# Expert stage of a transformer kernel: token numbers and weights of a step taken out of its rows before, not after, the scaling of an earlier step's results

## The chip, the cores and the metric

The kernel runs on one core of a Trainium2 chip. The metric is the device time of one execution of the whole program in microseconds (us); lower is better. The core's engines are TensorE (PE, matrix products; PEld is its loading of weights), VectorE (DVE), ScalarE (ACT), GpSimd (POOL) and SyncE (SP, which issues most DMAs). Each runs its own list of instructions in order, and they wait for one another by semaphores.

## What is computed

A tokenizer stage, four text-transformer layers, an additive-attention stage and a mixture of experts. Only the last is touched by the change. Of 3072 tokens (rows of 256 numbers) each goes to two of eight experts; an expert takes up to 960 rows, sends them through two matrix products with a GELU between, and the results, times each token's weight for that expert, are added back to the tokens:

```python
def _moe_forward(x, w_g, c_fc, c_proj):
    ...
    logits = xf @ w_g
    topv, topi = jax.lax.top_k(logits, TOP_K)
    ...
    exp_batches = jnp.einsum('nec,nd->ecd', sec_mask, xf)
    h = jax.nn.gelu(jnp.einsum('ecd,edh->ech', exp_batches, c_fc), approximate=False)
    exp_out = jnp.einsum('ech,ehd->ecd', h, c_proj)
    out = jnp.einsum('nec,ecd->nd', cb, exp_out)
```

## The kernel before

The function `expert_phase` works in 16 steps, n = 0 to 15; step n is one half (480 rows) of expert n//2. The rows of each expert have been gathered in memory beforehand (`dispatched`). Each row carries, behind its 256 numbers, the number of its token and its weights. A step's rows come into one of two slots (n % 2) of the tile `shared`, called `XE` in the code, as 4 groups of 120 rows; the step's results (`YO`) lie in two slots of the same tile.

Every matrix product is made of three: both operands are split into a high and a low part, and hi x hi, hi x lo and lo x hi are summed.

What each engine does for a step, by the names of the code:

- SP: `rows_in(n)` (line 1672) loads the step's rows into its slot. It waits until the rows of step n-2, which were there, have been transposed (`xe_tr`) and until their token numbers and weights have been taken out (`meta_done`). Behind it in SP's list, `weights_raw` loads 1 MB of an expert's raw weights into `w_raw`: for odd n from 3 on the first matrix of expert (n-1)/2 (line 1678), for even n from 4 on the second matrix of expert (n-2)/2 (line 1680). These wait, besides, for the split of the weights that lay there before (`fc_lo`, `pj_lo`).
- PE: `columns(n)` transposes the rows (line 1716, 8 matmuls), `up(n)` makes the first product (line 1730, 48 matmuls, in 8 parts m that go through four PSUM banks), `down(n)` the second (line 1745, 96 matmuls, in 4 groups t of 24, in two PSUM banks by turns, so that group 2 waits until the result of group 0 has been read).
- ACT: for each m the GELU (line 1780) and its high part (line 1782); after every second m one quarter of the high part of the raw weights that are to be used by a later step (line 1772, `weight_hi`). The first quarter waits for the DMA of those weights. Step n splits the weights whose load stands in SP's list behind `rows_in(n+2)`.
- DVE: `split_gelu(n)` makes the low parts of the GELU (line 1833) and of the weights (line 1827); `columns_out(n)` copies the transposed rows out of PSUM as high and low parts (lines 1816 and 1819); `rows_out(n)` scales the four groups of results by the weights into `YO` (line 1799); `meta(n)` is four small instructions (lines 1805 to 1809, 120 x 4 numbers each) that take the weights and the token numbers out of the slot of rows into the tiles `weight_of` and `token_of`, in slot n % 4 of each, and then signal `meta_done`.
- POOL: for each of the four groups an indirect DMA that adds the 120 results to their tokens in memory (line 1705). Each waits for its group of `rows_out` and for the DMA before it.

The order is written by hand. Before the loop, PE does `columns(0)`, `up(0)`, `columns(1)`; DVE does `columns_out`, `meta` for steps 0 and 1 with `split_gelu(0)` between. Iteration n of the loop is `up(n+1)`, `columns(n+2)`, `down(n)` on PE, and `split_gelu(n+1)`, `columns_out(n+2)`, `rows_out(n)`, `meta(n+2)` on DVE. ACT goes through the steps by itself. So `rows_in(n+4)`, and the raw weights that stand behind it, are held until iteration n's `meta(n+2)`, and those weights are first wanted by ACT in `up(n+2)`, which is the first work of the next iteration on PE. The raw weights of the last expert's second matrix stand behind the last rows together with those of its first.

Of the kernel before, what the change touches and what calls it, by code (L numbers as in the profile page):

```python
# [5 lines left out]
I32 = mybir.dt.int32  # L6
# [5 lines left out]
ALU = mybir.AluOpType  # L12
# [4 lines left out]
D = 256  # L17
# [11 lines left out]
CT = 120  # L29
# [168 lines left out]
def tok_phase(s, made):  # L198
# [8 lines left out]
    wraw = sb("tok_wraw", [F, 3, F])  # L207
    WT = sb("tok_wt", [F + 1, HT, 4 * F])
    wb = sb("tok_wbias", [P, 2, L_TOK])
# [21 lines left out]
    with blk:  # L231
        @blk.sync
        def _(sp):
            def batch_in(t):
                if t >= 2:
                    sp.wait_ge(g["proj_done"], START + 2 * t - 2)
                sp.dma_start(X1[0:F, t % 2, :], x[t]).then_inc(g[f"x_loaded{t % 2}"], 16)
# [3 lines left out]
            for i, n in enumerate(("L0_tok_Wq_b", "L0_tok_Wk_b", "L0_tok_Wv_b")):  # L241
                sp.dma_start(WT[F:F + 1, :, i * F:(i + 1) * F], a[n].rearrange("(o h n) -> o h n", o=1, h=1).to_broadcast([1, HT, F])).then_inc(g["tb_load"], 16)
            sp.dma_start(WT[F:F + 1, :, 3 * F:], a["L0_tok_out_b"].rearrange("(o h n) -> o h n", o=1, n=F)).then_inc(g["tb_load"], 16)
            batch_in(0)
# [22 lines left out]
        def _(pe):  # L267
            def project(t, lt):
# [4 lines left out]
                for h in range(HT):  # L273
                    last = nc.tensor.matmul(ps[:, 2 * lt + h // 2, (h % 2) * 256:(h % 2) * 256 + 256],
                                            xv[:, h, lt * P:(lt + 1) * P], WT[:, h, :], start=True, stop=True)
                last.then_inc(g["proj_done"], 1)
# [83 lines left out]
        def _(dve):  # L360
# [42 lines left out]
            for h in range(HT):  # L403
                nc.vector.tensor_copy(WT[0:F, h, 0:3 * F], ps[0:F, 0, 0:3 * F]).then_inc(g["tw_ready"], 1)
            nc.vector.tensor_copy(WT[0:F, :, 3 * F:], ident[0:F, None, 0:F].to_broadcast([F, HT, F])).then_inc(g["tw_ready"], 1)
            dve.wait_ge(g["tw_tr"], START + 2)
# [572 lines left out]
C_TOK, C_IDX, C_W0, C_W1 = D, D + 1, D + 2, D + 3  # L979
# [646 lines left out]
def expert_phase(s, made):  # L1626
# [5 lines left out]
    g = made  # L1632
    nc, a, K, ident, Hs, ps, sb = s["nc"], s["a"], s["K"], s["ident"], s["Hs"], s["ps"], s["sb"]
    TH = CTN // 2
# [6 lines left out]
    G4 = sb("gelu_raw", [P, 4, HALF])  # L1641
    GH = [sb(f"gelu_{x}", [P, 2, MC, HALF], F32R) for x in ("hi", "lo")]
    YO = s["shared"][0:CT, 2 * TH * ROW:2 * TH * (ROW + D)].rearrange("p (h t d) -> p h t d", h=2, t=TH)
    TI = sb("token_of", [CT, 4, TH], I32)
    WT = sb("weight_of", [CT, 4, 3, TH])
    PAIRS = ((0, 0), (0, 1), (1, 0))
    xd = s["xd"][0:SLOTS, :].rearrange("(s t p) d -> s p t d", t=TH, p=CT)
    FCB = (2, 3, 4, 7)
    STEPS = 2 * E
# [3 lines left out]
    def piece(n, i):  # L1653
        if n % 2 == 1 and (n + 1) // 2 < E:
            x, to, which = (n + 1) // 2, FC, 0
        elif n % 2 == 0 and n >= 2:
            x, to, which = n // 2, PJ, 1
        else:
            return None
        cols = slice(i * PW, (i + 1) * PW)  # L1660
        hi, lo = (v[:].rearrange("p c n -> p (c n)")[:, cols] for v in to[x % 2])
        return x, which, WS[:, which, cols], hi, lo

    blk = nc.Block()
    with blk:
# [30 lines left out]
        @blk.gpsimd  # L1696
        def _(pool):
            for n in range(STEPS):
                for t in range(TH):
                    pool.wait_ge(g["ye_done"], START + n * TH + t + 1)  # L1700
                    if t > 0:
                        pool.wait_ge(g[f"sw_added{n % 2}"], 16 * (TH * (n // 2) + t))
                    elif n > 0:
                        pool.wait_ge(g[f"sw_added{1 - n % 2}"], 16 * TH * ((n + 1) // 2))
                    pool.indirect_dma_start(out=s["acc"], out_offset=bass.IndirectOffsetOnAxis(ap=TI[:, n % 4, t:t + 1], axis=0),  # L1705
                                            in_=YO[:, n % 2, t, :], in_offset=None, compute_op=ALU.add).then_inc(g[f"sw_added{n % 2}"], 16)

        @blk.tensor
# [82 lines left out]
        @blk.vector  # L1791
        def _(dve):
            def rows_out(n):
                h = n % 2
                if n >= 2:
                    dve.wait_ge(g[f"sw_added{h}"], 16 * TH * (n // 2))
                for t in range(TH):
                    dve.wait_ge(g["down_mm"], START + n * TH + t + 1)
                    nc.vector.tensor_scalar(out=YO[:, h, t, :], in0=ps[0:CT, 5 + t % 2, 0:D], scalar1=WT[:, n % 4, 2, t:t + 1], scalar2=None, op0=ALU.mult).then_inc(g["ye_done"], 1)  # L1799

            def meta(n):
                h, e = n % 2, n // 2
                col = XE[:, h, :, :]
                index = float(E - e)
                nc.vector.scalar_tensor_tensor(out=WT[:, n % 4, 0, :], in0=col[:, :, C_IDX], scalar=index, in1=col[:, :, C_W0], op0=ALU.is_equal, op1=ALU.mult)
                nc.vector.scalar_tensor_tensor(out=WT[:, n % 4, 1, :], in0=col[:, :, C_IDX], scalar=index, in1=col[:, :, C_W1], op0=ALU.not_equal, op1=ALU.mult)
                nc.vector.tensor_copy(TI[:, n % 4, :], col[:, :, C_TOK].bitcast(I32)).then_inc(g["meta_eq"], 1)
                dve.wait_ge(g["meta_eq"], START + n + 1)
                nc.vector.tensor_tensor(out=WT[:, n % 4, 2, :], in0=WT[:, n % 4, 0, :], in1=WT[:, n % 4, 1, :], op=ALU.add).then_inc(g["meta_done"], 1)

            def columns_out(n):
                h = n % 2
                dve.wait_ge(g["fc_mm"], START + n * MC - MC)
                for c in range(DC):
                    dve.wait_ge(g["xe_tr"], START + 2 * n + (c + 1))
                    nc.vector.tensor_copy(XT[0][:, h, c, :], ps[:, c, 0:HALF]).then_inc(g["xt_hi"], 1)  # L1816
                for c in range(DC):
                    dve.wait_ge(g["xt_hi"], START + 2 * n + (c + 1))
                    nc.vector.tensor_tensor(out=XT[1][:, h, c, :], in0=ps[:, c, 0:HALF], in1=XT[0][:, h, c, :].bitcast(F32), op=ALU.subtract).then_inc(g["xt_done"], 1)  # L1819

            def weight_lo(n, i):
                made = piece(n, i)
                if made is None:
                    return
                x, which, raw, hi, lo = made
                dve.wait_ge(g[("fc_hi", "pj_hi")[which]], START + PIECES * (x - 1) + i + 1)
                nc.vector.tensor_tensor(out=lo, in0=raw, in1=hi.bitcast(F32), op=ALU.subtract).then_inc(g[("fc_lo", "pj_lo")[which]], 1)

            def split_gelu(n):
                dve.wait_ge(g["down_mm"], START + n * TH - TH)  # L1830
                for m in range(MC):
                    dve.wait_ge(g["g_hi"], START + n * MC + m + 1)
                    nc.vector.tensor_tensor(out=GH[1][:, n % 2, m, :], in0=G4[:, m % 4, :], in1=GH[0][:, n % 2, m, :].bitcast(F32), op=ALU.subtract).then_inc(g["g_split"], 1)  # L1833
                    if m % 2 == 1:
                        weight_lo(n, m // 2)

            columns_out(0)
            meta(0)
            split_gelu(0)
            columns_out(1)  # L1840
            meta(1)
            for n in range(STEPS):
                if n + 1 < STEPS:
                    split_gelu(n + 1)
                if n + 2 < STEPS:
                    columns_out(n + 2)
                rows_out(n)
                if n + 2 < STEPS:
                    meta(n + 2)


def _constants():
# [52 lines left out]
```

## Time and profile before

| | us |
|---|---|
| median of 3 runs (range) | 1546.35 (1544.58 to 1547.54) |
| profiled execution, its own time | 1546.5 |
| its span from the first to the last instruction | 1544.5 |
| PE busy | 1295.7 (84%) |
| DVE busy | 779.6 (50%) |
| ACT busy | 513.2 (33%) |
| POOL busy | 245.7 (16%) |

The profile is that of one execution. A page of it gives busy times, the chain of work that ended last (followed back from the last instruction), and the costliest groups of instructions. The trace behind it can be asked for who waited for whom, for single instructions in order of time, and for busy times and PE's granted clock in a stretch. The expert stage runs from about 1075 us to the end of the span; the loop's first `down` starts near 1113 us and the last one ends at about 1514 us. A profile's busy share is a mean over stages with different limits, so what follows is read within this stage.

### The profile page before, as it was taken

The numbers are of one execution on the slowest core, as the hardware profiler recorded it, in microseconds if no ns is written. First come the engines' busy times: TensorE is split into PE (matmuls) and PEld (weight loads), VectorE is DVE, ScalarE is ACT, GpSimd is POOL, SyncE is SP. The second block draws the span as 40 slices with busy tenths as digits, with TensorE's granted clock in tenths as the row PEclk, the third lists the DMA queues.
The fourth block names the chain that finished last, engine by engine and source line by source line (L and its number), as shares of the span: only waits on it lengthen the run. The fifth ranks groups of instructions, "written<-read, shape, count | busy, mean of one in ns | idle before, by whom it ended". The sixth has DMA issues, their size and how long they took to land. (4 is left out here: it accounts for less than half of the span.)

```text
span 1544.5 us, 19305 instructions
## 1 busy us (share of the span) xinstructions
PE 1295.7 (84%) x7198; PEld 913.7 (59%) x7198; DVE 779.6 (50%) x1935; ACT 513.2 (33%) x1121; POOL 245.7 (16%) x248
## 2 busy tenths in 40 slices
PE   5885789999999999998689898851888988989992
PEld 3663456565656575655435455431787878878892
DVE  2785455665747474745634545551534435444440
ACT  1110334334343424342124443310534335343430
POOL 2000000110101010101100022224022222222222
PEclk9886689999999999999879998965899999989996
DMA  3062000003000300000140001112134242342314
GB/s 90 22 203 53 1 1 1 1 1 100 1 1 2 99 1 1 1 1 0 55 210 12 21 35 42 39 41 88 53 66 94 57 100 57 69 91 57 87 24 101
DMA packets 57724, 76.39 MB, mean 49 GB/s; under 512 B 11360, under 2 KB 51552, under 8 KB 57056
## 3 DMA queue, kind: packets, MB, share of 16 engines
q1 hardware_dynamic: 44080, 57.94, 12.4%
q0 software_dynamic: 11904, 15.31, 5.8%
q10 hardware_dynamic: 1648, 1.90, 0.4%
q8 instruction: 58, 0.95, 0.3%
q14 instruction: 34, 0.28, 0.1%
HBM read 49.62 MB, written 28.66 MB: 51 GB/s over the span
## 5 line engine op out<-in xcount | busy, mean ns | idle before, releaser
L1705 POOL DMA_INDIRECT mixed_rows<-shared,token_of x64 | 103.0, 1610 | 358.4 <-DVE shared L1799 187.3
L1745 PE MATMUL banks<-w_proj_hi,gelu_hi 128*120 128x256 f32 x512 | 147.6, 288 | 10.2 <-DVE shared L1799 10.2
L1745 PE MATMUL banks<-w_proj_hi,gelu_lo 128*120 128x256 f32 x512 | 145.3, 284 | 0.0
L1745 PE MATMUL banks<-w_proj_lo,gelu_hi 128*120 128x256 f32 x512 | 145.3, 284 | 0.0
L869 DVE TENSOR_REDUCE neg_max<-banks 128x8 f32<-128x1024 f32 x64 | 78.2, 1222 | 132.1 <-PE banks L572 132.1
L1730 PE MATMUL banks<-x_expertT_hi,w_fc_hi 128*128 128x480 f32 x256 | 106.4, 416 | 34.5 <-ACT gelu_raw L1780 29.1
L630 PE MATMUL banks<-h1T,w 128*128 128x512 f32 x256 | 126.7, 626 | 0.5 <-ACT h1T L776 0.5
L1780 ACT ACTIVATE gelu_raw<-banks 128x480 f32<-128x480 f32 x128 | 71.6, 559 | 164.7 <-issue 156.7
L1833 DVE TENSOR_TENSOR gelu_lo<-gelu_raw,gelu_hi 128x480 fp32r<-128x480 f32 x128 | 84.3, 658 | 83.3 <-ACT gelu_hi L1782 83.3
L641 PE MATMUL banks<-w,ff1T 128*128 128x256 f32 x512 | 121.4, 384 | 0.8 <-ACT ff1T L782 0.8
L641 PEld LDWEIGHTS banks<-w,ff1T 128*128 128x128 f32 x512 | 94.5, 190 | 17.8 <-issue 4.6
L1730 PE MATMUL banks<-x_expertT_hi,w_fc_lo 128*128 128x480 f32 x256 | 103.8, 406 | 0.0
L1730 PE MATMUL banks<-x_expertT_lo,w_fc_hi 128*128 128x480 f32 x256 | 103.7, 405 | 0.0
L1745 PEld LDWEIGHTS banks<-w_proj_hi,gelu_hi 128*120 128x120 f32 x512 | 95.1, 186 | 12.7 <-DVE shared L1799 12.7
L1179 PE MATMUL banks<-shared,a_gT 128*128 128x512 f32 x192 | 101.4, 653 | 0.0
L772 ACT ACTIVATE probsT<-banks 128x512 f32<-128x512 f32 x128 | 69.5, 595 | 88.1 <-PE banks L590 88.1
L1745 PEld LDWEIGHTS banks<-w_proj_lo,gelu_hi 128*120 128x120 f32 x512 | 95.2, 186 | 0.0
L1745 PEld LDWEIGHTS banks<-w_proj_hi,gelu_lo 128*120 128x120 f32 x512 | 95.1, 186 | 0.0
L586 PE MATMUL banks<-qT_masked,kT 32*128 32x256 f32 x512 | 84.7, 421 | 9.7 <-ACT shiftT L764 9.7
L572 PE MATMUL banks<-kT_masked,qT 32*128 32x256 f32 x512 | 77.4, 422 | 13.2 <-ACT qT_masked L757 13.2
L1730 PEld LDWEIGHTS banks<-x_expertT_hi,w_fc_hi 128*128 128x128 f32 x256 | 52.4, 205 | 47.7 <-ACT gelu_raw L1780 34.0
L1782 ACT ACTIVATE gelu_hi<-gelu_raw 128x480 fp32r<-128x480 f32 x128 | 77.5, 605 | 4.1
(236 smaller groups left out, 2308.4 us busy)
## 6 DMA issues: line engine op xcount, KB each, us to landing
w<-in_L_txt_W SPq DMA_DIRECT2D x8, 1024.0 KB, 7.8
w_raw<-in_L_ffn_c_fc SPq DMA_DIRECT2D x8, 1024.0 KB, 7.5
w_raw<-in_L_ffn_c_proj SPq DMA_DIRECT2D x8, 1024.0 KB, 7.7
dispatched<-zero_rows SPq DMA_DIRECT2D x4, 1950.0 KB, 12.6
shared<-dispatched SPq DMA_DIRECT2D x16, 487.5 KB, 5.3
mixed_rows<-hidden SPq DMA_DIRECT2D x24, 128.0 KB, 1.8
tok_x<-in_x SPq DMA_DIRECT2D x8, 256.0 KB, 3.6
out<-mixed_rows SPq DMA_DIRECT2D x2, 768.0 KB, 7.4
```

Of the source, the lines that this page charges most:

```text
L572: last = nc.tensor.matmul(ps[:, BA + x, c * 256:(c + 1) * 256], QT[r:r + 32, c, j * P:(j + 1) * P], K2[r:r + 32, c, j, :, :].rearrange("p ...
L586: nc.tensor.matmul(ps[:, BB + x, c * 256:(c + 1) * 256], KT[r:r + 32, c, j * P:(j + 1) * P], Q2[r:r + 32, c, j, :, :].rearrange("p e l -> ...
L630: last = nc.tensor.matmul(ps[:, BD[m % 2], :], w_of(t)["w1"][:, c, m * P:(m + 1) * P], h1T[:, c, :], start=(c == 0), stop=(c == DC - 1))
L641: last = nc.tensor.matmul(ps[:, BD[j % 2], 0:D], F1T[:, m, j * P:(j + 1) * P], w_of(t)["w2"][:, m, :], start=(m == 0), stop=(m == MC - 1))
L869: ch.link(nc.vector.tensor_reduce(out=NM[:], in_=ps[:, BA:BA + 2, :].rearrange("p b (i l) -> p (b i) l", i=4), op=ALU.max, axis=AX.X, nega ...
L1179: last = nc.tensor.matmul(ps[:, bank, :], GT[:, j, c, :], W[:, c, 2 * i:2 * i + 2, :].rearrange("p i n -> p (i n)"), start=False, stop=(c ...
L1705: pool.indirect_dma_start(out=s["acc"], out_offset=bass.IndirectOffsetOnAxis(ap=TI[:, n % 4, t:t + 1], axis=0), in_=YO[:, n % 2, t, :], in ...
L1730: last = nc.tensor.matmul(ps[:, FCB[m % 4], 0:HALF], FC[e % 2][x][:, c, m * P:(m + 1) * P], XT[y][:, h, c, :], start=((c, x, y) == (0, 0, ...
L1745: last = nc.tensor.matmul(ps[0:CT, 5 + t % 2, 0:D], GH[x][:, h, m, t * CT:(t + 1) * CT], PJ[e % 2][y][:, m, :], start=((m, x, y) == (0, 0, ...
L1780: nc.scalar.activation(G4[:, m % 4, :], ps[:, FCB[m % 4], 0:HALF], ACT.Gelu).then_inc(g["gelu_done"], 1)
L1782: nc.scalar.activation(GH[0][:, h, m, :], G4[:, m % 4, :], ACT.Copy).then_inc(g["g_hi"], 1)
L1833: nc.vector.tensor_tensor(out=GH[1][:, n % 2, m, :], in0=G4[:, m % 4, :], in1=GH[0][:, n % 2, m, :].bitcast(F32), op=ALU.subtract).then_in ...
```

## The change

`meta(n + 2)` moves in front of `rows_out(n)`, directly behind `columns_out(n + 2)`. Before, `rows_out(n)` first waited until POOL's DMAs of step n-2 had ended, and with four slots step n+2 writes where step n-2 was read; now `meta(n+2)` runs ahead of that wait, so both tiles get eight slots in place of four. No instruction is added or dropped, and no size of a transfer changes.

```diff
-    TI = sb("token_of", [CT, 4, TH], I32)
-    WT = sb("weight_of", [CT, 4, 3, TH])
+    RING = 8
+    TI = sb("token_of", [CT, RING, TH], I32)
+    WT = sb("weight_of", [CT, RING, 3, TH])
...
-                    nc.vector.tensor_scalar(out=YO[:, h, t, :], in0=ps[0:CT, 5 + t % 2, 0:D], scalar1=WT[:, n % 4, 2, t:t + 1], scalar2=None, op0=ALU.mult).then_inc(g["ye_done"], 1)
+                    nc.vector.tensor_scalar(out=YO[:, h, t, :], in0=ps[0:CT, 5 + t % 2, 0:D], scalar1=WT[:, n % RING, 2, t:t + 1], scalar2=None, op0=ALU.mult).then_inc(g["ye_done"], 1)
...
                     columns_out(n + 2)
+                    meta(n + 2)
                 rows_out(n)
-                if n + 2 < STEPS:
-                    meta(n + 2)
```

The other lines of the difference put `n % RING` in place of `n % 4`, in `meta` and in POOL's indirect DMA. The names in the rows below are a line of the code, an operation, and the tile written <- the tiles read, with their size.

DVE in the middle of the loop, one iteration's end and the next one's beginning, before:

```order
L1827 TENSOR_TENSOR w_proj_lo<-w_raw,w_proj_hi 128x512
L1816 CAST x_expertT_hi<-banks 128x480 x2
L1819 TENSOR_TENSOR x_expertT_lo<-banks,x_expertT_hi 128x480 x2
L1799 TENSOR_SCALAR shared<-banks,weight_of 120x256 x4
L1805 SCALAR_TENSOR_TENSOR weight_of<-shared 120x4
L1806 SCALAR_TENSOR_TENSOR weight_of<-shared 120x4
L1807 COPY token_of<-shared 120x4
L1809 TENSOR_TENSOR weight_of<-weight_of 120x4
L1833 TENSOR_TENSOR gelu_lo<-gelu_raw,gelu_hi 128x480 x2
```

DVE at the same place after the change (the lines of the stage's engines have numbers one higher):

```order
L1828 TENSOR_TENSOR w_proj_lo<-w_raw,w_proj_hi 128x512
L1817 CAST x_expertT_hi<-banks 128x480 x2
L1820 TENSOR_TENSOR x_expertT_lo<-banks,x_expertT_hi 128x480 x2
L1806 SCALAR_TENSOR_TENSOR weight_of<-shared 120x4
L1807 SCALAR_TENSOR_TENSOR weight_of<-shared 120x4
L1808 COPY token_of<-shared 120x4
L1810 TENSOR_TENSOR weight_of<-weight_of 120x4
L1800 TENSOR_SCALAR shared<-banks,weight_of 120x256 x4
L1834 TENSOR_TENSOR gelu_lo<-gelu_raw,gelu_hi 128x480 x2
```

The four small instructions of lines 1805 to 1809 have passed the four scalings of line 1799, each of which waits for its group of PE's `down`. This is so in all 14 iterations that have a step n+2.

SP's list in the same part of the loop, with the semaphores that each DMA waits for, before:

```order
L1672 DMA shared<-dispatched 120x4x260 [waits meta_done,xe_tr]
L1678 DMA w_raw<-in_L_ffn_c_fc 128x2x1024 [waits fc_lo]
L1672 DMA shared<-dispatched 120x4x260 [waits meta_done,xe_tr]
L1680 DMA w_raw<-in_L_ffn_c_proj 128x8x256 [waits pj_lo]
L1672 DMA shared<-dispatched 120x4x260 [waits meta_done,xe_tr]
L1678 DMA w_raw<-in_L_ffn_c_fc 128x2x1024 [waits fc_lo]
```

Nothing moves in SP's list; what moves is the place on DVE from which `meta_done` is signalled.

## Rows read from the trace of the kernel before

**Rows 1.** The page's chain of work that ended last, shares of the span by line.

```profile
PE banks L1745 7%; PE banks L1730 3%; DMA w_raw<-in_L_ffn_c_proj 3%; DMA w_raw<-in_L_ffn_c_fc 3%; ACT gelu_raw L1780 2%; DMA mixed_rows<-shared,token_of 2%; DVE x_expertT_hi L1816 1%; DVE shared L1799 1%; DVE x_expertT_lo L1819 1%; ACT gelu_hi L1782 1%; ACT w_fc_hi L1772 0%; ACT w_proj_hi L1772 0%; DVE gelu_lo L1833 0%; PE banks L1716 0%; DMA shared<-dispatched 0%
```

**Rows 2.** Who waited for whom, 1120.41 to 1451.69: total us, times, longest.

```profile
ACT w_proj_hi L1772 <- DMA w_raw<-in_L_ffn_c_proj: 31.9, 6, 6.3
...
ACT w_fc_hi L1772 <- DMA w_raw<-in_L_ffn_c_fc: 31.5, 6, 6.1
...
PE banks L1730 <- ACT gelu_raw L1780: 29.1, 12, 3.4
...
PE banks L1745 <- DVE shared L1799: 8.4, 11, 1.9
```

**Rows 3.** The same view for SP's queue, whole span.

```profile
SPq L1671 <- DVE weight_of L1809: 343.1, 14, 27.8
```

**Rows 4.** The chain that ended last, in order of time: start, us, what.

```profile
1120.41 5.95 PE banks L1745 x48
...
1203.67 5.96 PE banks L1745 x48
1211.01 7.56 DMA w_raw<-in_L_ffn_c_fc
...
1451.69 7.46 PE banks L1745 x48
1459.15 10.46 PE banks L1730 x48
1469.61 0.82 PE banks L1716 x8
1470.43 11.25 PE banks L1745 x96
```

**Rows 5.** Instructions in order of time, DVE, iteration 3: start, us, instruction [idle before].

```profile
1203.14 0.86 DVE L1799 TENSOR_SCALAR shared<-banks,weight_of 120x256 f32<-120x256 f32 x2
...
1210.05 0.16 DVE L1805 SCALAR_TENSOR_TENSOR weight_of<-shared 120x4 f32<-120x4 f32 x1
...
1210.40 0.16 DVE L1809 TENSOR_TENSOR weight_of<-weight_of 120x4 f32<-120x4 f32 x1
```

**Rows 6.** The same view, SP, the same iteration.

```profile
1210.64 0.32 SPq L1672 DMA_DIRECT2D shared<-dispatched  x1
1211.01 0.46 SPq L1678 DMA_DIRECT2D w_raw<-in_L_ffn_c_fc  x1
```

**Rows 7.** The same view, DVE, iteration 13.

```profile
1473.48 1.21 DVE L1819 TENSOR_TENSOR x_expertT_lo<-banks,x_expertT_hi 128x480 fp32r<-128x480 f32 x2
1474.61 0.47 DVE L1799 TENSOR_SCALAR shared<-banks,weight_of 120x256 f32<-120x256 f32 x1
1476.06 0.48 DVE L1799 TENSOR_SCALAR shared<-banks,weight_of 120x256 f32<-120x256 f32 x1 [0.97 <-PE banks L1745]
```

**Rows 8.** The same view, ACT, iteration 13.

```profile
1462.91 0.62 ACT L1772 ACTIVATE w_proj_hi<-w_raw 128x512 fp32r<-128x512 f32 x1
```

**Rows 9.** DMAs into the raw-weight tile, issue to landing.

```profile
DMA to landing us min/median/max: 4.9/7.7/9.6
```

**Rows 10.** In order of time, POOL: steps 3 and 4, and step 14's first.

```profile
1208.36 1.57 POOL L1705 DMA_INDIRECT mixed_rows<-shared,token_of  x1 [2.86 <-DMA mixed_rows<-shared,token_of]
1213.11 1.59 POOL L1705 DMA_INDIRECT mixed_rows<-shared,token_of  x1 [3.17 <-DMA mixed_rows<-shared,token_of]
1219.84 1.57 POOL L1705 DMA_INDIRECT mixed_rows<-shared,token_of  x1 [5.14 <-DMA mixed_rows<-shared,token_of]
1231.07 1.59 POOL L1705 DMA_INDIRECT mixed_rows<-shared,token_of  x1 [9.65 <-DVE shared L1799]
...
1495.85 1.59 POOL L1705 DMA_INDIRECT mixed_rows<-shared,token_of  x1 [4.25 <-DVE shared L1799]
```

**Rows 11.** Stretch, length, busy us of PE/PEld/DVE/ACT/POOL (instructions), PE's clock, DMA share, GB/s.

```profile
1203.60:1230.80 27.20, 24.62 (x152) 22.20 (x152) 12.21 (x26) 10.92 (x20) 6.33 (x4) 0.94 0.35 76
...
1459.15:1481.69 22.54, 22.54 (x154) 21.04 (x153) 12.17 (x24) 10.83 (x20) 6.33 (x4) 1.00 0.17 21
```

More of the change, by code:

```diff
@@ L1704, in _ @@
                         pool.wait_ge(g[f"sw_added{1 - n % 2}"], 16 * TH * ((n + 1) // 2))
-                    pool.indirect_dma_start(out=s["acc"], out_offset=bass.IndirectOffsetOnAxis(ap=TI[:, n % 4, t:t + 1], axis=0),
+                    pool.indirect_dma_start(out=s["acc"], out_offset=bass.IndirectOffsetOnAxis(ap=TI[:, n % RING, t:t + 1], axis=0),
                                             in_=YO[:, n % 2, t, :], in_offset=None, compute_op=ALU.add).then_inc(g[f"sw_added{n % 2}"], 16)
@@ L1804, in meta @@
                 index = float(E - e)
-                nc.vector.scalar_tensor_tensor(out=WT[:, n % 4, 0, :], in0=col[:, :, C_IDX], scalar=index, in1=col[:, :, C_W0], op0=ALU.is_equal, op1=ALU.mult)
-                nc.vector.scalar_tensor_tensor(out=WT[:, n % 4, 1, :], in0=col[:, :, C_IDX], scalar=index, in1=col[:, :, C_W1], op0=ALU.not_equal, op1=ALU.mult)
-                nc.vector.tensor_copy(TI[:, n % 4, :], col[:, :, C_TOK].bitcast(I32)).then_inc(g["meta_eq"], 1)
+                nc.vector.scalar_tensor_tensor(out=WT[:, n % RING, 0, :], in0=col[:, :, C_IDX], scalar=index, in1=col[:, :, C_W0], op0=ALU.is_equal, op1=ALU.mult)
+                nc.vector.scalar_tensor_tensor(out=WT[:, n % RING, 1, :], in0=col[:, :, C_IDX], scalar=index, in1=col[:, :, C_W1], op0=ALU.not_equal, op1=ALU.mult)
+                nc.vector.tensor_copy(TI[:, n % RING, :], col[:, :, C_TOK].bitcast(I32)).then_inc(g["meta_eq"], 1)
                 dve.wait_ge(g["meta_eq"], START + n + 1)
-                nc.vector.tensor_tensor(out=WT[:, n % 4, 2, :], in0=WT[:, n % 4, 0, :], in1=WT[:, n % 4, 1, :], op=ALU.add).then_inc(g["meta_done"], 1)
+                nc.vector.tensor_tensor(out=WT[:, n % RING, 2, :], in0=WT[:, n % RING, 0, :], in1=WT[:, n % RING, 1, :], op=ALU.add).then_inc(g["meta_done"], 1)
             def columns_out(n):
```

## The prediction

> **What bounds the kernel now.** I read the chain of work that ended last first. By line it names PE's two products of the expert stage and, beside them, the two DMAs of raw weights [rows 1]. A transfer on that chain is not hidden: something at the end of it stood still. The waits of the stretch from iteration 0's `down` to iteration 12's say who [rows 2]: ACT waited 31.9 + 31.5 us for raw weights, 12 times, so 5.3 us each; PE waited 29.1 us for ACT's GELU, 12 times, because ACT's list is in order and the GELUs stand behind the weights' split; and PE waited 8.4 us more for DVE's scaling of results. The chain in order of time [rows 4] gives the length: from 1120.41 (group 2 of `down(0)`) to 1451.69 (group 2 of `down(12)`) are 331.28 us, 27.61 for each of 12 steps. Step 14's `up`, `columns` and `down(13)` at the end, where the weights had long been there, take 10.46 + 0.82 + 11.25 = 22.53 us [rows 4]. So each of the 12 steps is 5.08 us longer than PE's own work.
>
> The stretches confirm it and split it [rows 11]: in the stalled step PE is busy 24.62 of 27.20 us at a granted clock of 0.94, in the free one 22.54 of 22.54 us at 1.00, for nearly the same matmuls (152 and 154 recorded). About 2.6 us are idle time, the other 2.1 are matmuls at the lower of the two levels (1.2 GHz) behind the idle time. A fully busy PE kept the higher level in the free step, so removing the idle time should give back both.
>
> Why do the weights come late? SP waited 343.1 us, 14 times, for DVE's line 1809, the last of `meta` [rows 3]. In iteration 3 DVE begins the results' scaling at 1203.14, `meta` at 1210.05 and its last instruction at 1210.40 [rows 5]; SP issues the rows at 1210.64 and the weights at 1211.01 [rows 6], and ACT gets them 7.56 us later [rows 4]. So the load is held by four small instructions that need nothing of what stands ahead of them: `rows_out` only waits for PE.
>
> **What the change does, part by part.**
>
> *The load moves earlier.* `meta` will begin where `rows_out` began, 1210.05 - 1203.14 = 6.91 us earlier in this frame, more than the 5.3 us that ACT waits. But the frame shrinks when the stall goes, so the margin must be worked out in the free step. Count from 1459.15, where `up(14)` begins [rows 4]. `columns_out` ends at 1474.61 [rows 7], at +15.46. The weights go out 1211.01 - 1210.05 = 0.96 us after `meta` begins [rows 5, 6], at +16.42. ACT comes to the first quarter of weights at 1462.91 [rows 8], +3.76 in its own step, so at 22.53 + 3.76 = +26.29 for the next one. The load may take 9.87 us from its issue. It takes 7.7 in the median and 9.6 at most [rows 9]. It is hidden, with about 2 us to spare in the usual case. Nothing else holds it: the weights' own wait is for a split done one step earlier, and in SP's list they follow the rows by 0.37 us [rows 6].
>
> *`meta` now stands ahead of `rows_out`.* Its four instructions take 1210.40 + 0.16 - 1210.05 = 0.51 us of DVE [rows 5], and behind them wait PE (group 2 of `down` needs the bank of group 0) and POOL. In the free step group 0's scaling starts at 1474.61 and takes 0.47, ending at 1475.08; DVE then waits 0.97 us for group 1, which it gets at 1476.06 [rows 7], and only there does PE come to group 2. The spare time is about 0.9 us with some 0.1 for signals, so 0.51 fits: nothing. If I misjudge that and it all lands on PE, it costs 12 x 0.51 = 6 us. In iteration 0 there is no spare time: `up(1)` was itself held by weights whose load this change leaves where it is, and PE waits for DVE at 1120.41. There the 0.51 us count once.
>
> *The end of the stretch.* `down(12)`'s second half took 7.46 us, behind a stall with lowered clock [rows 4]; half of 11.25 is 5.63.
>
> *Eight slots in place of four* change addresses alone: nothing in time.
>
> *POOL* keeps its 64 adds. In step 3 they follow one another by 4.75 us, or 6.73 us beside a load, and POOL then sits idle 9.65 us for the next step's results [rows 10]. The sum for a shorter step is two ordinary gaps, one beside the load, and a fourth like the ordinary: 3 x 4.75 + 6.73 = 20.98, under 22.53. The program's tail is POOL's, eight adds from 1495.85 on; POOL was then waiting for DVE [rows 10], so the tail moves along with PE.
>
> **The sum.** Before, from 1120.41 to the start of `up(14)` at 1459.15: 338.74 us. After: 0.51 + 5.63 + 12 x 22.53 = 276.50. The gain is 62.2 us. The profiled execution's own time was 1546.5 (2.0 more than its span), 0.15 from the median of 1546.35, so both give 1484.2. I keep back 0.8 us for a little more lowered clock in iteration 0, where PE's idle time becomes longer (a `down` half with it took 7.46 in place of 5.95 [rows 4], so 1.5 at most): **1485**.
>
> **The rivals.**
>
> *POOL becomes the bound.* The load now starts with the first add and not after the second, so it may lie across more of them. With two slow gaps a step needs 2 x 4.75 + 2 x 6.73 = 22.96 us, 0.43 over PE: 12 x 0.43 = 5, so 1490. With three, 24.94: 12 x 2.41 = 29, so 1514. For it: the slow gap beside the load [rows 10]. Against it: the load lasts some 8 us, and a slow gap is nearly that long, so the second add falls at its end; and the two slots of results let POOL lag a step before anybody waits. The Trainium skill (DMA: Bandwidth & Descriptors, Queues, rings and completion order) says that each DMA engine goes round the queues that have work, packet by packet; by that, adds and load slow each other wherever they overlap, as the 6.73 beside 4.75 here shows [rows 10].
>
> *The load gets slower where it now lies and stays partly exposed.* Beyond 9.87 us, what the load takes more makes ACT, the split weights on DVE, `columns_out` and the scaling late, and PE's step grows by about the same, since the next load goes out later too. At 12 us: 12 x 2.13 = 26, so 1511. For it: 9.6 has been seen, and two adds of a step now lie closer to the load. Against it: that 9.6 is an extreme; the median is 2 us under the limit [rows 9].
>
> *Slower than before.* The same mechanism, further: a step of 27.61 us is reached when the load takes 9.87 + 5.08 = 14.95 us, nearly twice the median of 7.7. From there on each us more costs 12: at 16 us, 1546.5 + 12.6 = 1559. Nothing in [rows 9] comes near.
>
> *The change doesn't do what it says.* If the weights were held by something other than `meta`, only its 0.51 us in front of `rows_out` would stay: 1546.5 + 6 = 1552. The 14 waits of SP all name line 1809 [rows 3], which speaks against it.
>
> **How the numbers follow.** The forecast (load hidden; 1482 to 1492, the upper end being `meta`'s 6 us on PE's path) has 0.79; POOL as the bound (1490 to 1514) 0.08; a load partly exposed (1492 to 1540) 0.08; slower by the load 0.03; slower by `meta` alone 0.02. Two measurements of this kernel tell a difference of about 0.2%, 3 us. Faster by more: 0.95; slower by more: 0.05 less the cases so mild that they end within the 3 us, so 0.04, and 0.01 for the same. The low end is 1481: PE's own work lets no more than 62.2 go, and the runs of before spread by 3. For the high end I take in the lower part of the two middle cases: 1502.
>
> **What would show it.** In the changed kernel's profile: SP's two DMAs issued before the first scaling of a step and not after the fourth; ACT's waits for raw weights down from 12 to none in the loop's stretch, the one in `up(1)` left; PE's waits for the GELU gone there, its granted clock near 1.00, and adds starting every 22.5 us in place of 27.6; DVE's wait for group 1's product shortened from 0.97 to about 0.46. If ACT still waits for weights, the margin of 9.87 was wrong; if PE waits for DVE's scaling in each step, the spare 0.9 was; if POOL's idle time before a step's first add is gone, POOL has become the bound.

## The result, and the profile after

| | median us (range) |
|---|---|
| before | 1546.94 (1544.58 to 1548.94) |
| after | 1486.65 (1485.00 to 1487.18) |

The ratio is 0.961 (95% interval 0.9592 to 0.9628): 60.3 us less. The profiled execution of the changed kernel took 1487.18 us, its span is 1485.2. Every line number of the expert stage is one higher than before.

The page's chain that ended last, by engine:

```profile
PE 24%; DMA 1%; issue 1%; DVE 0%; ACT 0%; POOLq 0%
```

DMA is down to 1%. In [rows 1] the raw weights' two loads alone had 6% of the span.

Who waited for whom in the expert stage of the changed kernel (1075 to 1490 us; total, times, longest):

```profile
POOL mixed_rows L1706 <- DMA mixed_rows<-shared,token_of: 184.6, 48, 7.7
...
POOL mixed_rows L1706 <- DVE shared L1800: 107.1, 15, 52.3
...
ACT w_fc_hi L1773 <- DMA w_raw<-in_L_ffn_c_fc: 2.3, 1, 2.3
...
PE banks L1746 <- DVE shared L1800: 2.0, 1, 2.0
```

The 12 waits of ACT for raw weights in [rows 2] are gone, and so is PE's waiting for the GELU. What is left of either kind is the one wait for weights in `up(1)`, 2.3 us, and one wait of PE for DVE behind it, 2.0 us. POOL waits for its own DMAs for longer and for DVE less, which comes back below (e8).

SP and DVE, iteration 3 of the changed kernel, in order of time:

```profile
1190.25 0.32 SPq L1673 DMA_DIRECT2D shared<-dispatched  x1
1190.63 0.46 SPq L1679 DMA_DIRECT2D w_raw<-in_L_ffn_c_fc  x1
```

```profile
1189.68 0.15 DVE L1806 SCALAR_TENSOR_TENSOR weight_of<-shared 120x4 f32<-120x4 f32 x1
...
1190.02 0.16 DVE L1810 TENSOR_TENSOR weight_of<-weight_of 120x4 f32<-120x4 f32 x1
1190.10 0.48 DVE L1800 TENSOR_SCALAR shared<-banks,weight_of 120x256 f32<-120x256 f32 x1
1191.09 0.48 DVE L1800 TENSOR_SCALAR shared<-banks,weight_of 120x256 f32<-120x256 f32 x1 [0.51 <-PE banks L1746]
```

SP sends rows and weights out beside the first scaling of the iteration; in [rows 5, 6] the four scalings came first. And ACT takes up those weights in the next step:

```profile
1200.48 0.62 ACT L1773 ACTIVATE w_fc_hi<-w_raw 128x512 fp32r<-128x512 f32 x1
```

From the issue at 1190.63 to this there are 9.85 us, the load's limit (9.87 had been worked out). The loads into the tile, from issue to landing:

```profile
DMA to landing us min/median/max: 5.1/7.4/10.9
```

The 10.9 us belong to the last load, issued at 1371.25, 0.5 us behind another one of 1 MB; nobody waits for it. The ones in the loop land 6.7 to 8.9 us after their issue, so the slowest has about 1 us left.

The chain in order of time (start, us, what): the second half of `down(0)`, one whole step behind it, and the beginnings of `up(5)` and of `up(14)`:

```profile
1121.71 7.45 PE banks L1746 x48
1129.16 10.46 PE banks L1731 x48
1139.62 0.82 PE banks L1717 x8
1140.44 11.25 PE banks L1746 x96
...
1196.72 10.46 PE banks L1731 x48
...
1399.36 10.46 PE banks L1731 x48
```

From 1129.16 to 1399.36 there are 12 steps of 22.52 us, against 27.61 before and 22.53 in the step that the forecast took for free. PE does not stand still and its granted clock stays at its upper level (2.4 GHz), as the stretch of one step shows (columns as in [rows 11], where the stalled step had 0.94):

```profile
1208.00:1230.54 22.54, 22.54 (x155) 21.05 (x154) 12.19 (x25) 10.82 (x21) 6.84 (x4) 1.00 0.46 91
```

### The profile page after: what moved, and what is told of

Read it like the earlier page. It is cut to its first block and busy times, and to the rows that moved or that the text cites. A ratio compares the mean times of both kernels' runs of the same rounds, so it can differ in the third digit from the quotient of the medians.

```text
span 1485.2 us, 19305 instructions
## 1 busy us (share of the span) xinstructions
PE 1273.1 (86%) x7198; PEld 900.5 (61%) x7198; DVE 779.6 (52%) x1935; ACT 511.4 (34%) x1121; POOL 248.0 (17%) x248
## 5 line engine op out<-in xcount | busy, mean ns | idle before, releaser
L1731 PE MATMUL banks<-x_expertT_hi,w_fc_hi 128*128 128x480 f32 x256 | 98.6, 385 | 5.4 <-issue 5.4
L1731 PE MATMUL banks<-x_expertT_hi,w_fc_lo 128*128 128x480 f32 x256 | 99.1, 387 | 0.0
L1731 PE MATMUL banks<-x_expertT_lo,w_fc_hi 128*128 128x480 f32 x256 | 98.5, 385 | 0.0
L1800 DVE TENSOR_SCALAR shared<-banks,weight_of 120x256 f32<-120x256 f32 x64 | 30.9, 483 | 91.8 <-PE banks L1746 91.8
```

What stands on the lines that cost most here:

```text
L1731: last = nc.tensor.matmul(ps[:, FCB[m % 4], 0:HALF], FC[e % 2][x][:, c, m * P:(m + 1) * P], XT[y][:, h, c, :], start=((c, x, y) == (0, 0, ...
```

## The experiments

All are measured beside the kernel before: its median was 1547.8 us for e1 to e4, 1547.5 for e5 to e8 and 1546.7 for e9 and e10.

### What releases the load: e1 and e10

**e1** leaves every DVE instruction where it was before, and turns SP's list: the weights of a step stand ahead of its rows, so not behind the wait for `meta` of two steps earlier.

```diff
             for n in range(STEPS):
-                rows_in(n)
                 if n % 2 == 1 and 1 <= (n - 1) // 2 < E:
                     weights_raw((n - 1) // 2, 0)
                 if n % 2 == 0 and 1 <= (n - 2) // 2 < E:
                     weights_raw((n - 2) // 2, 1)
+                rows_in(n)
```

> The kernel before, with `meta` left behind `rows_out`; only SP's list changes: each load of raw weights stands ahead of the rows of the same step instead of behind them, so it no longer waits for `meta`. Theory (the gain is the raw weights' earlier load, nothing else): the gain comes without moving any DVE instruction, 1484 to 1487 us; a little under the changed kernel is possible, since the first expert's load goes out early too. Rival (the gain comes from the rows being asked for earlier, or from the four small instructions no longer standing in front of the next GELU's low part): no gain, about 1547 us.

Measured: 1482.19 us (1481.38 to 1482.56), ratio to before 0.9576 (0.9551 to 0.9602). The gain comes without moving `meta`. SP's issues in this kernel:

```profile
1170.91 0.32 SPq L1672 DMA_DIRECT2D shared<-dispatched  x1
1171.28 0.46 SPq L1678 DMA_DIRECT2D w_raw<-in_L_ffn_c_fc  x1
1193.41 0.32 SPq L1672 DMA_DIRECT2D shared<-dispatched  x1
1193.78 0.47 SPq L1680 DMA_DIRECT2D w_raw<-in_L_ffn_c_proj  x1
```

Rows and weights still go out as a pair near the end of an iteration, but the weights of a pair are now those of the step after, a whole step ahead of their use. So what counted was when the weights are asked for, not the DVE instructions as such.

**e10** is the counterpart: the changed kernel with `meta` in front, while SP holds rows and weights until all four groups are scaled.

```diff
             for n in range(STEPS):
+                if n >= 4:
+                    sp.wait_ge(g["ye_done"], START + TH * (n - 4) + 4)
                 rows_in(n)
```

> The changed kernel, with `meta` in front, but SP holds rows and weights together until the four groups of `rows_out` are scaled. Beside the run that held the weights alone (1521.7 us) it shows what the earlier rows are worth there. The release is 0.5 us earlier than in the kernel before (which waits for `meta` behind the scaling) and `meta` costs DVE 0.5 us in front of it, so these two cancel. Theory (all of the gain comes through SP's list, none by DVE's order): 1547 us, within 4. Rival (`meta` in front has a worth or a price by itself): 6 us or more to either side.

Measured: 1544.51 us (1541.88 to 1549.21), ratio 0.9993 (0.9977 to 1.001), no change. With the loads held, `meta`'s new place on DVE is worth nothing, as the theory says (that its two half microseconds offset each other was argued there and is not measured apart).

### Whether it is the weights alone: e2, e9 and e3

**e2** holds only the weights, after `rows_in(n)`; the rows go out early.

```diff
                 rows_in(n)
+                if n >= 4:
+                    sp.wait_ge(g["ye_done"], START + TH * (n - 4) + 4)
                 if n % 2 == 1 and 1 <= (n - 1) // 2 < E:
```

> The changed kernel, `meta` early and the rows loaded early, but SP holds the raw weights behind them until all four groups of `rows_out` are scaled, which is where they were released before. Theory (the load): the whole gain goes, and 0.51 us of `meta` stand in front of a scaling that PE waits for in 12 steps, so 1547 + 6 = 1553 us. Rival (the rows or DVE's order): 1487 us as in the changed kernel.

Measured: 1521.73 us (1518.88 to 1527.56), ratio 0.9824 (0.9796 to 0.9851). Neither was right: 26 of the 60 us stay although the weights are held as before. Against e10, which differs by the rows alone, early rows are worth some 23 us. e2's waits (total, times, longest), and the time of its weight loads from issue to landing:

```profile
PE banks L1748 <- DVE shared L1802: 24.8, 13, 2.3
ACT w_proj_hi L1775 <- DMA w_raw<-in_L_ffn_c_proj: 17.9, 6, 4.8
...
ACT w_fc_hi L1775 <- DMA w_raw<-in_L_ffn_c_fc: 12.9, 6, 2.6
...
PE banks L1733 <- ACT gelu_raw L1783: 1.9, 1, 1.9
```

```profile
DMA to landing us min/median/max: 5.0/5.9/8.1
```

ACT waits 30.8 us in 12 waits, 2.6 each, not 5.3: a load without 0.5 MB of rows right ahead of it lands 5.9 us after its issue in the median, where [rows 9] has 7.7. And with ACT 2.6 us late PE's `up` hardly stops (one wait, of 1.9 us); the lateness goes on through the weights' split, `columns_out` and the scaling on DVE, and PE loses 24.8 us there. (The release here is 0.5 us earlier than in the kernel before, whose `meta` came last; that I had left out, and `meta` in front takes it up again.)

**e9** asks whether the rows weigh on the weights only when they are ahead. It is the kernel before with the same point of release for both, but in turned order.

```diff
+                if n >= 4:
+                    sp.wait_ge(g["xe_tr"], START + 2 * n - 2)
+                    sp.wait_ge(g["meta_done"], START + n - 1)
+                    if n % 2 == 1:
+                        weights_raw((n - 1) // 2, 0)
+                    else:
+                        weights_raw((n - 2) // 2, 1)
                 rows_in(n)
+                if n == 3:
+                    weights_raw(1, 0)
...
```

> The kernel before, `meta` behind `rows_out`, and rows and weights released at the same point as there; only their order in SP's list is turned: weights, then rows, from step 4 on. It asks whether the 0.5 MB of rows ahead of the weights are a part of the weights' delay, as the runs that held the weights back alone suggest (issue to landing 5 to 6 us in the median there, 7.7 in the kernel before). Theory (the rows ahead cost the weights about 2 us): ACT waits 2.4 us less for each, 2.9 in place of 5.3, and the steps end about 2.4 us earlier, 1547 - 12 x 2.4 = 1518 us. Rival (the two loads share the DMA engines in either order): the weights only go out 0.4 us earlier, 1547 - 5 = 1542 us.

Measured: 1532.42 us (1529.53 to 1536.12), ratio 0.9903 (0.9874 to 0.9932), between the two expectations. ACT's waits for weights:

```profile
ACT w_proj_hi L1777 <- DMA w_raw<-in_L_ffn_c_proj: 23.6, 6, 5.4
...
ACT w_fc_hi L1777 <- DMA w_raw<-in_L_ffn_c_fc: 21.2, 6, 5.5
```

They are 44.8 us, 3.7 each; e2 has 2.6, the kernel before 5.3. But the mean hides two kinds of step. Two loads and the wait for each, with POOL's last add before it:

```profile
1205.51 1.57 POOL L1710 DMA_INDIRECT mixed_rows<-shared,token_of  x1 [3.04 <-DMA mixed_rows<-shared,token_of]
1207.58 0.37 SPq L1678 DMA_DIRECT2D w_raw<-in_L_ffn_c_fc  x1
1214.89 0.63 ACT L1777 ACTIVATE w_fc_hi<-w_raw 128x512 fp32r<-128x512 f32 x1 [4.46 <-DMA w_raw<-in_L_ffn_c_fc]
...
1232.07 1.57 POOL L1710 DMA_INDIRECT mixed_rows<-shared,token_of  x1 [3.11 <-DMA mixed_rows<-shared,token_of]
1235.60 0.37 SPq L1680 DMA_DIRECT2D w_raw<-in_L_ffn_c_proj  x1
1241.31 0.63 ACT L1777 ACTIVATE w_proj_hi<-w_raw 128x512 fp32r<-128x512 f32 x1 [2.86 <-DMA w_raw<-in_L_ffn_c_proj]
```

The second load, issued 3.5 us behind an add, lands after 5.7 us and ACT waits 2.86 us for it, as the theory says; the first, issued 2.1 us behind an add, takes 7.3. So it goes for 12 loads of this run, each with rows 0.46 us behind it: five are issued 3.5 to 3.7 us behind an add and land after 5.1 to 6.1 us, six 2.0 to 2.1 us behind one and land after 6.7 to 8.3, and one at 2.8 us lands after 6.0. Rows behind the weights therefore cost a load little by themselves, 0.7 us at most: e3 below has the same 3.5 us to the last add and no rows near, and its loads land after 5.4 us in the median. Rows ahead do cost it: in e10 the three loads issued 3.3 to 3.5 us behind an add, with rows 0.37 us ahead, land after 6.8 to 7.3 us. The Trainium skill (DMA: Bandwidth & Descriptors, Queues, rings and completion order) says that on each DMA engine the descriptors of a queue are consumed in ring order, though a later one may finish its write before an earlier one; by the order alone rows behind would cost nothing, and the five loads agree with that to within 0.7 us. That the other six were late because the add before them was less far along is only read off these times; no run here moves the adds by themselves, so it is not shown.

**e3** holds the weights for three groups in place of four.

```diff
-                    sp.wait_ge(g["ye_done"], START + TH * (n - 4) + 4)
+                    sp.wait_ge(g["ye_done"], START + TH * (n - 4) + 3)
```

> As the run that holds the weights for four groups, but for three. Theory (the load, with a margin): group 2 is scaled about 20.2 us into a step, the weights go out at 20.6 and land some 7.5 later, at 28.1, where ACT comes to them at 26.3: 1.8 us late, of which DVE's spare time of about 0.45 takes some; 1.4 us for each of 12 steps, 1487 + 17 = 1504 us. Rival (the load hardly matters): 1487 us. If idle time on PE also lowers its clock, up to 1525 us.

Measured: 1487.28 us (1486.20 to 1488.98), ratio 0.9611 (0.9584 to 0.9638), as the changed kernel. I had taken 7.5 us for the load, the time with the rows ahead of it. It lands sooner by itself, and what remains of the waits is next to nothing:

```profile
DMA to landing us min/median/max: 4.9/5.4/7.6
```

```profile
ACT w_proj_hi L1775 <- DMA w_raw<-in_L_ffn_c_proj: 0.5, 2, 0.4
```

**e7** holds them for two groups.

> As the run that holds the weights for four groups, but for two. Theory (a margin of some 2 us): group 1 is scaled about 17.4 us into a step, the weights go out at 17.8 and land at 25.3 where ACT comes to them at 26.3: hidden, 1487 to 1490 us. If the margin is smaller than worked out, up to 1500 us.

Measured: 1486.15 us (1485.61 to 1486.87), the same as the changed kernel and 1 us under the range expected. Its weights go out 1.3 us behind the rows and land 7.1 us after that in the median; in e3 they go out 4.2 us behind them and take 5.4. So with the rows sent ahead by themselves a release behind the third of the four groups keeps the whole gain, and one behind the fourth loses 35 us of it. The changed kernel's own load, with the rows right ahead of it, has 9.85 - 7.4 = 2.4 us in hand in the median.

### What `meta`'s place costs: e4 and e5

**e4** puts one more DVE instruction between `meta` and `rows_out`.

```diff
                     meta(n + 2)
+                    nc.vector.tensor_reduce(EXTRA[:, n:n + 1], K[0:CT, 0:C_ALL], axis=AX.X, op=ALU.max)
                 rows_out(n)
```

> The changed kernel with one more DVE instruction of about 1 us between `meta` and `rows_out` (a maximum over a constant tile, written to an unused place). It measures DVE's spare time ahead of group 0's scaling, in the trace of the changed kernel 0.5 us. Theory (spare time of 0.5, then PE's second bank waits): 0.5 us for each of 13 steps and 1 us in the first, 1487 + 7.5 = 1494.5 us. Rival (no spare time, each us counts): 1487 + 14 = 1501 us. Rival (DVE's place doesn't matter): 1487 us.

Measured: 1498.82 us (1497.62 to 1500.74), 12.2 over the changed kernel, between the two that reckoned with DVE. The extra instruction on DVE, in order of time:

```profile
1191.07 0.16 DVE L1811 TENSOR_TENSOR weight_of<-weight_of 120x4 f32<-120x4 f32 x1
1191.15 1.08 DVE L1850 TENSOR_REDUCE extra<-consts 120x1 f32<-120x899 f32 x1
1192.15 0.86 DVE L1801 TENSOR_SCALAR shared<-banks,weight_of 120x256 f32<-120x256 f32 x2
```

The scaling starts 1.00 us later than it would have. PE in the next step, around the wait for it, and the first matmul of `up` behind the wait in the step shown on DVE:

```profile
1215.20 0.28 PE L1747 MATMUL banks<-w_proj_hi,gelu_lo 128*120 128x256 f32 x1
1216.04 0.38 PE L1747 MATMUL banks<-w_proj_hi,gelu_hi 128*120 128x256 f32 x1 [0.56 <-DVE shared L1801]
```

```profile
1198.46 0.38 PE L1732 MATMUL banks<-x_expertT_hi,w_fc_hi 128*128 128x480 f32 x1
```

PE's last matmul of group 1 starts at 1215.20, and its matmuls follow one another by 0.12 us, so group 2 could have gone on at 1215.32; it starts at 1216.04, 0.72 late. From group 2 to `up` it then takes 1198.46 - 1192.68 = 5.78 us (group 2 starts at 1192.68 in the first of the two steps, as the chain says). The same in the changed kernel, where nothing waits:

```profile
1190.89 0.28 PE L1746 MATMUL banks<-w_proj_hi,gelu_hi 128*120 128x256 f32 x1
...
1196.56 0.38 PE L1731 MATMUL banks<-x_expertT_hi,w_fc_hi 128*128 128x480 f32 x1
```

The matmul of 1190.89 is the 49th of `down`, so the first of group 2, and from it to `up` there are 5.67 us. So 0.72 of waiting and 0.11 of slower restart make the 0.83; a step, from one group 2 to the next, takes 23.36 us in the chain, 0.84 more than 22.52:

```profile
1192.68 5.96 PE banks L1747 x48
...
1216.04 2.03 PE banks L1747 x15
```

The spare time is therefore 1.00 - 0.72 = 0.28 us and not 0.5: PE goes on to group 2 at 1190.89, while DVE is told of group 1 at 1191.09. 13 x 0.84 and 1.0 for the first step are 11.9 of the 12.2 us.

**e5** has both changes, `meta` in front and e1's list.

> The changed kernel and SP's list with the weights ahead of the rows. Against the kernel with that list alone it shows what `meta`'s new place costs or gives where the load is free anyway. Theory (0.51 us fit in DVE's spare time): within 1.5 us of that kernel. Rival (`meta` early has a worth of its own by the rows): several us faster. Rival (the place costs PE time): 6 us slower.

Measured: 1481.80 us (1480.86 to 1482.09), ratio 0.9578 (0.9562 to 0.9594), against 1482.19 for e1: no difference. `meta` in front costs nothing: its half microsecond fits, if only by 0.28.

### What is left: e6 and e8

**e6** is the changed kernel with the loads for expert 1, which wait for nothing, moved to the second step.

```diff
                 rows_in(n)
+                if n == 1:
+                    weights_raw(1, 0)
+                    weights_raw(1, 1)
-                if n % 2 == 1 and 1 <= (n - 1) // 2 < E:
+                if n % 2 == 1 and 2 <= (n - 1) // 2 < E:
...
```

> The changed kernel, with the loads of expert 1's raw weights, which wait for nothing, moved ahead to the second step's rows. It takes away the one wait of ACT for weights that is left (2.3 us in `up(1)`), and with it DVE's lateness and the lowered clock of iteration 0: 2.0 us of PE waiting and 7.45 in place of 5.6 us for half a `down`. Theory: 3 to 5 us faster, 1482 to 1484 us. Rival (PE's `up(1)` waits for its transposed rows anyway and the load slows these): no change, 1487 us.

Measured: 1482.70 us (1481.41 to 1484.59), 4 us under the changed kernel: the wait in `up(1)` and what follows from it. It is also where e1 and e5 have their 4.5 to 5 us from: their lists send that load out early too, and in neither does ACT wait for raw weights any more. e5 at 1481.8 is the fastest of all kernels here, with e1 and e6 within a microsecond.

**e8** makes the 14 loads of raw weights 8 KB small.

```diff
-                    sp.dma_start(WS[:, 0, :].rearrange(...), a["L0_ffn_c_fc"][x].rearrange(...)).then_inc(g["ew_loaded0"], 16)
+                    sp.dma_start(WS[:, 0, 0:16], a["L0_ffn_c_fc"][x][0:P, 0:16]).then_inc(g["ew_loaded0"], 16)
```

> The changed kernel with 8 KB in place of 1 MB in each of the 14 loads of raw weights of the expert stage, so experts 1 to 7 compute with the wrong weights. It takes away what the loads do to POOL's adds and to all else. Theory (the loads are hidden and POOL is not the bound): the slow first gap between a step's adds goes from 7 to 9 us to about 4.7, and the time stays within 3 us of 1487, but for the first step's wait of 2 to 5 us. Rival (POOL's adds, slowed by the loads, hold the steps up): more than 6 us faster.

Measured: 1482.80 us (1481.88 to 1484.13), the same as e6, where the loads have full size and the first wait is gone as well. The loads are hidden, and POOL holds nothing up. POOL's adds in a step of the changed kernel, and in one of e8:

```profile
1213.81 1.59 POOL L1706 DMA_INDIRECT mixed_rows<-shared,token_of  x1 [2.98 <-DVE shared L1800]
1222.03 2.01 POOL L1706 DMA_INDIRECT mixed_rows<-shared,token_of  x1 [6.63 <-DMA mixed_rows<-shared,token_of]
1227.15 1.59 POOL L1706 DMA_INDIRECT mixed_rows<-shared,token_of  x1 [3.10 <-DMA mixed_rows<-shared,token_of]
1231.73 1.64 POOL L1706 DMA_INDIRECT mixed_rows<-shared,token_of  x1 [2.99 <-DMA mixed_rows<-shared,token_of]
1236.42 1.59 POOL L1706 DMA_INDIRECT mixed_rows<-shared,token_of  x1 [3.05 <-DMA mixed_rows<-shared,token_of]
```

```profile
1208.12 1.59 POOL L1706 DMA_INDIRECT mixed_rows<-shared,token_of  x1 [6.35 <-DVE shared L1800]
1213.38 1.57 POOL L1706 DMA_INDIRECT mixed_rows<-shared,token_of  x1 [3.67 <-DMA mixed_rows<-shared,token_of]
1218.21 1.79 POOL L1706 DMA_INDIRECT mixed_rows<-shared,token_of  x1 [3.26 <-DMA mixed_rows<-shared,token_of]
1222.85 1.57 POOL L1706 DMA_INDIRECT mixed_rows<-shared,token_of  x1 [2.84 <-DMA mixed_rows<-shared,token_of]
1230.66 1.59 POOL L1706 DMA_INDIRECT mixed_rows<-shared,token_of  x1 [6.25 <-DVE shared L1800]
```

The four gaps of the changed kernel, 8.22, 5.12, 4.58 and 4.69, fill 22.61 us, as much as a step of PE; the add that opens the next step, at 1236.42, waits for the DMA before it and not for DVE. In e8 the first gap is 5.26 (about 4.7 was expected; the rows still go out beside it), and the add at 1230.66 waits for DVE, with POOL idle for 6.25 us. So the load takes about 3 us of POOL's step, and in the changed kernel POOL is on the brink of being the bound.

## Why the prediction was right

1486.65 against a forecast of 1485, range 1481 to 1502. Step by step:

*What bounds.* That the raw weights were late because SP held them for `meta` is shown from both sides: with another release the gain is there without `meta` (e1), with `meta` and the old release it is not (e10).

*The margin.* The limit came out at 9.85 us, 9.87 had been worked out, and the loads stayed under it in the loop. The 9.6 us that the prediction took for the slowest load were those of the kernel before's last one (issued at 1433.18, 0.5 us behind another load), which stands alone, as the 10.9 does after the change; in the loop no load took more than 8.7 before. But the step was right for a reason that I had only half seen. I took the load's 7.7 us for a property of the load; some 2 us of it are the rows ahead of it (e2, e3, e10). This changes nothing in the margin here, where the rows still go out right ahead, but the expectation for e2 failed by 31 us over it.

*The clock and the idle time.* Both came back: 22.52 us a step at a clock of 1.00.

*`meta` ahead of `rows_out`.* DVE's wait for group 1 fell from 0.97 to 0.51 us (0.46 forecast), and PE waits behind it only in iteration 0. But the spare 0.9 us was read off the wrong event: I took DVE's hearing of group 1 for the moment at which PE comes to group 2, and PE is there 0.2 us earlier (e4). 0.28 us were left, not 0.4 to 0.5. The term came out as nothing all the same, by a smaller margin than was worked out.

*The sum.* The forecast had 62.2 us less span; it became 59.3. Of the 2.9 missing, 1.8 are iteration 0, where half a `down` took 7.45 us in place of 5.63 (I kept back 0.8, knowing that it might be 1.5); 0.9 are the program ahead of the expert stage, which took that much longer in this execution (the first rows' load goes out at 1075.70, before at 1074.83), 0.5 are the tail (from the start of `up(14)` to the span's end 85.8 us, before 85.4), and 0.2 came back in the steps.

*POOL.* This is the term that was mis-sized: 20.98 us a step were forecast, with 6.73 for the gap beside a load, read from one step. In the kernel before that gap has 7.1 us in the mean of 12 steps, and 6.73 is the second shortest. After the change it is the first gap of a step, and 8.1 in the mean of the 11 steps whose first adds start at 1145.81 to 1370.99. The second and third are 4.7 and 4.8, so with a fourth of 4.7 POOL needs 22.3 us of PE's 22.5. The cause is therefore not the one named in that rival, the load over more of the adds: one gap alone is long, and longer than before. What differs is that the load now starts with the add (1190.63 and 1190.88), where it started 2.1 us ahead of it (1211.01 and 1213.11); that this is the reason is likely and not tested. POOL's idle time before a step's first add, the sign that had been named, fell from about 9.6 us to about 3.5, of which some 3 are spent on the add before. It cost nothing, as e8 shows, but that the forecast held here with 0.2 us to spare is luck.

## What to carry to other kernels

In a queue that is worked off in order, look at what stands in front of a transfer that comes late: here 1 MB of weights waited on a condition that belonged to the transfer ahead of it, and either signalling that condition earlier or turning the two was worth 4%. Work out the margin in the frame of the step that will be there when the stall is gone, not of the stalled one. When a stall goes, list the engines that merely fitted into the old step (here POOL, which now needs some 22.3 of the 22.5 us), since they bound the next gain.

## What the runs showed of the hardware that was not expected

- The same 1 MB load landed 5.4 us after its issue in the median with rows 4.2 us ahead of it (e3), 7.1 with rows 1.3 us ahead (e7), and 7.4 with rows 0.37 us ahead (after). Rows 0.46 us behind it left it at 5.1 to 6.1 us where POOL's last add had started 3.5 to 3.7 us earlier; where it had started 2.0 to 2.1 us earlier, the load took 6.7 to 8.3 (e9).
- PE begins the next group of matmuls 0.2 us before DVE starts on the group just ended (1190.89 and 1191.09), and behind a wait of 0.7 us its 48 matmuls took 0.11 us longer than unbroken (5.78 and 5.67 us), at a granted clock of 1.00 (e4).
- One add of 120 rows follows another after 4.6 to 4.8 us with no load beside it, and after 8.1 in the mean when rows and weights, 1.5 MB, go out with it (after).
